# Expert stage in another order, expert choice from logits, and query normalisation on ScalarE, in a one-core layer kernel

## The edit

In attention Q_NORM, the product of a head's softmax query with the reciprocal of its sum, moves from VectorE (one product of 128x1024) to ScalarE (eight of 128x128), and all the lists of attention are in another order. In the expert stage:

- the two best experts are found among the logits; the probabilities of the two are worked out in a step of their own, WEIGH, for both batches at once, behind slot 6 of batch 0
- RU 0 to 3 stand ahead of SCATTER 0; their low halves and those of SU and SD are GpSimd's, those of RU 4 to 7 VectorE's; the down weights are requested before the second half of up
- turning, logits and routing of batch 1 and SCATTER 1 stand ahead of all slots
- statistics of the first layer norm in two halves; block 1 is turned through the two y banks

```diff
-        "Q_MAX": ..., "Q_NORM": {"q_dve": 1},
+        "Q_MAX": ..., "Q_NORM": {"q_act": 1},
...
+                if name == "Q_NORM":                                   # ScalarE
+                    after(act, "q_pool", ("Q_GATE", step[1]))
+                    after(act, "q_dve", ("Q_GATE", step[1]))
+                    for i in range(NT):
+                        last = act.activation(q_soft[:, i, :], q_soft[:, i, :], ACT.Identity, scale=q_rec[:, i:i + 1])
+                    last.then_inc(sems["q_act"], 1)
...
-                if name == "Q_NORM":                                   # VectorE
-                    dve.tensor_tensor(q_soft[:, :, :], q_soft[:, :, :], bcast(q_rec), ALU.mult).then_inc(sems["q_dve"], 1)
...
-POOL_LOTS = 6
+POOL_LOTS = 4
...
-    plan = [("STAT",), ("DEV",), ("LN", 0), ("GATE",), ("X1", 0), ("LN", 1), ("X1", 1), ("LOGITS", 0), ("LOGITS", 1), ("BACK", 0), ("BACK", 1),
-            ("ROUTE", 0, 0), ("SU", 0), ("SU", 1), ("ROUTE", 0, 1), ("SU", 2), ("SD",), ("UP", 0, 0), ("ROUTE", 0, 2), ("UP", 0, 1), ("ORDER",), ("RANK", 0), ("ROUTE", 0, 3),
-            ("DOWN", 0, 0), ("SCATTER", 0), ("RU", 0), ("UP", 0, 2), ("DOWN", 0, 1), ("RU", 1), ("UP", 1, 0), ("DOWN", 0, 2), ("RU", 2), ("SHARED", 0),
-            ("RU", 3), ("UP", 1, 1), ("DOWN", 1, 0), ("RU", 4), ("RU", 5), ("UP", 1, 2), ("LN", 2), ("RU", 6), ("LN", 3), ("DOWN", 1, 1), ("RU", 7), ("DOWN", 1, 2), ("SHARED", 1),
-            ("RD", 0), ("RD", 1), ("RD", 2), ("RD", 3)]
-    plan += slots(0, {0: [("X1", 2)], 1: [("X1", 3)], 2: [("LOGITS", 2)], 3: [("LOGITS", 3), ("BACK", 2)], 4: [("BACK", 3), ("ROUTE", 1, 0)], 6: [("ROUTE", 1, 1)],
-                      8: [("ROUTE", 1, 2)], 9: [("RANK", 1)], 10: [("ROUTE", 1, 3), ("SCATTER", 1)]})
+    plan = [("STAT", 0), ("DEV", 0), ("LN", 0), ("GATE",), ("LN", 1), ("SU", 0), ("STAT", 1), ("DEV", 1), ("X1", 0), ("SU", 1), ("TURN", 1), ("LOGITS", 0), ("SU", 2),
+            ("LOGITS", 1), ("BACK", 0), ("SD",), ("BACK", 1), ("ROUTE", 0, 0), ("ORDER",), ("RU", 0), ("UP", 0, 0), ("RU", 1), ("RANK", 0), ("ROUTE", 0, 1), ("RU", 2), ("RU", 3),
+            ("UP", 0, 1), ("DOWN", 0, 0), ("SCATTER", 0), ("LN", 2), ("LN", 3), ("UP", 0, 2), ("DOWN", 0, 1), ("RU", 4), ("UP", 1, 0), ("RU", 5), ("DOWN", 0, 2),
+            ("SHARED", 0), ("RU", 6), ("UP", 1, 1), ("DOWN", 1, 0), ("RU", 7), ("RD", 0), ("UP", 1, 2), ("DOWN", 1, 1), ("X1", 2), ("LOGITS", 2), ("DOWN", 1, 2), ("SHARED", 1),
+            ("RD", 1), ("X1", 3), ("LOGITS", 3), ("BACK", 2), ("BACK", 3), ("RD", 2), ("ROUTE", 1, 0), ("RANK", 1), ("RD", 3), ("ROUTE", 1, 1), ("SCATTER", 1)]
+    plan += slots(0, {6: [("WEIGH",)]})
...
-    return step in (("SU", 0), ("SU", 1)) or step[0] == "RD" or (step[0] == "RU" and step[1] >= POOL_LOTS)
+    return step[0] == "RD" or (step[0] == "RU" and step[1] >= POOL_LOTS)
...
+            upto(sp, "w_low_pool", ("SD",))
+            sp.dma_start(rd_raw, down_d).then_inc(in_rd, 16)
             upto(sp, "w_low_pool", ("RU", E // 2 - 1))
             upto(sp, "w_high", ("RU", E // 2 - 1))
             sp.dma_start(ru_raw[1], up_d[:, 1, :, :]).then_inc(in_ru, 16)
-            upto(sp, "w_low_pool", ("SD",))
-            upto(sp, "w_low", ("SU", 1))
-            sp.dma_start(rd_raw, down_d).then_inc(in_rd, 16)
...
                 if step[2] == 0:                                       # ROUTE on VectorE
-                    upto(dve, "logits", ("BACK", 2 * b + 1))
-                    dve.tensor_reduce(top[:, part], of_batch(logits), AX.X, ALU.max).then_inc(r, 1)
...
-                    for j in range(part.start, part.stop):
-                        last = dve.max(best[:, j, :], prob[:, j, :])
+                    for i in (2 * b, 2 * b + 1):
+                        dve.wait_ge(S["logits"], reached[("BACK", i)]["logits"])
+                        for j in tiles_at(i):
+                            last = dve.max(best[:, j, :], logits[:, j, :])
...
+                if name == "WEIGH":
+                    dve.tensor_tensor(prob[:, :, :], logits[:, :, :], best[:, :, 0:1].to_broadcast([P, B * NT, E]), ALU.subtract).then_inc(w, 1)
+                    dve.tensor_tensor(share[:, :, :], best[:, :, 0:K], best[:, :, 0:1].to_broadcast([P, B * NT, K]), ALU.subtract).then_inc(w, 1)
+                    dve.wait_ge(S["expo"], 1)
+                    dve.tensor_reduce(total[:, :], prob[:, :, :], AX.X, ALU.add).then_inc(w, 1)
+                    dve.reciprocal(inv[:, :], total[:, :]).then_inc(w, 1)
+                    dve.tensor_tensor(share[:, :, :], share[:, :, :], inv[:, :].unsqueeze(2).to_broadcast([P, B * NT, K]), ALU.mult).then_inc(w, 2)
```

More of the change, by code:

```diff
@@ L538, in handle @@
                 if name == "QG_TURN":
-                    after(pe, "q_dve", ("Q_NORM", step[2]))
+                    after(pe, "q_act", ("Q_NORM", step[2]))
                     transposes(q_soft, step[1], bank, full)
@@ L1012, in expert_counts @@
     if name == "ROUTE":
-        return [{"route": 2, "expo": 1}, {"route": 4}, {"route": 4}, {"route": 9}][step[2]]
+        return [{"route": 5}, {"route": 9}][step[2]]
     return {
-        "STAT": {"stat": 1}, "DEV": {"dev": 1, "dev_inv": 2}, "LN": {"ln": 1}, "X1": {"c_full": 2, "x1_high": 2, "x1_low": 2},
+        "STAT": {"stat": 1}, "DEV": {"dev": 1, "dev_inv": 2}, "LN": {"ln": 1}, "X1": {"c_full": 2, "x1_high": 2, "x1_low": 2}, "WEIGH": {"weigh": 6, "expo": 2},
+        "TURN": {"first_full": 2, "x1_high": 2, "x1_low": 2},
         "GATE": {"gate_high": 1, "gate_low": 1}, "LOGITS": {"c_full": 1, "logits_moved": 1}, "BACK": {"c_full": 1, "logits": 1},
@@ L1034 @@
     "c": {"X1": ("x1_low", 2), "LOGITS": ("logits_moved", 1), "BACK": ("logits", 1), "RANK": ("route", 1), "T2": ("h_low", 1)},
-    "y": {"DOWN": ("y_done", 2), "SDOWN": ("s_out", 1)},
+    "y": {"TURN": ("x1_low", 2), "DOWN": ("y_done", 2), "SDOWN": ("s_out", 1)},
 }
@@ L1089, in experts @@
         std_all, rstd_all, shift_all = (sb(f"{n}_all", [P, B * NT]) for n in ("std", "rstd", "shift"))
-        top, total, inv = (sb(n, [P, B * NT]) for n in ("top", "total", "inv"))
+        total, inv = (sb(n, [P, B * NT]) for n in ("total", "inv"))
+        share = sb("share", [P, B * NT, K])
         logits, prob, best, place = (sb(n, [P, B * NT, E]) for n in ("logits", "prob", "best", "place"))
@@ L1135, in bank_free @@
                 if old[0] == "RANK":
-                    old = ("ROUTE", old[1], 3)
+                    old = ("ROUTE", old[1], 1)
                 pe.wait_ge(S[name], reached[old][name] - (parts - 1 - part))
@@ L1146, in tiles_of, with tiles_at, turn_of, turning @@
             return slice(i * UNIT, (i + 1) * UNIT)
+        def tiles_at(i):
+            return range(i * UNIT, (i + 1) * UNIT)
         def block_cols(i):
             return slice(i % 2 * QW, (i % 2 + 1) * QW)
+        def turn_of(i):
+            return ("TURN" if i == 1 else "X1", i)
+        def turning(step, c):
+            return bank_of("y" if step[0] == "TURN" else "c", step, c)
         def lot(step):
@@ L1232, in _ @@
                 name = step[0]
-                if name == "X1":
+                if name in ("X1", "TURN"):
                     i = step[1]
@@ L1236, in _ @@
                     for c in range(CT):
-                        bank_free(pe, "c", step, c)
+                        bank_free(pe, "y" if name == "TURN" else "c", step, c)
                         for j in range(UNIT):
-                            last = pe.transpose(bank_of("c", step, c)[:, j * P:(j + 1) * P], xs[:, i * UNIT + j, c * P:(c + 1) * P], ident[:, :])
-                        last.then_inc(S["c_bank_full"], 1)
+                            last = pe.transpose(turning(step, c)[:, j * P:(j + 1) * P], xs[:, i * UNIT + j, c * P:(c + 1) * P], ident[:, :])
+                        last.then_inc(S["first_full" if name == "TURN" else "c_bank_full"], 1)
                 if name == "LOGITS":
@@ L1243, in _ @@
                     upto(pe, "gate_low", ("GATE",))
-                    upto(pe, "x1_low", ("X1", i))
+                    upto(pe, "x1_low", turn_of(i))
                     bank_free(pe, "c", step)
@@ L1258, in _ @@
                     b = step[1]
-                    upto(pe, "route", ("ROUTE", b, 2))
+                    upto(pe, "route", ("ROUTE", b, 0))
                     upto(pe, "order_moved", ("ORDER",))
@@ L1302, in _ @@
                     if s == 0:
-                        upto(pe, "route", ("ROUTE", b, 3))
+                        upto(pe, "route", ("ROUTE", b, 1))
                         weight_ready(pe, ("RU", POOL_LOTS - 1))
+                        weight_ready(pe, ("RU", RU_LOTS - 1))
                         weight_ready(pe, ("RD", RD_LOTS - 1))
@@ L1336, in _ @@
                 if name == "DEV":
+                    part = slice(step[1] * NT, (step[1] + 1) * NT)
                     act.wait_ge(S["eps_set"], 1)
-                    upto(act, "stat", ("STAT",))
```

(101 more changed lines are left out.)

10 lines of the change are left out of this document (4 added, 6 removed), and 37 rows, old and new, of tables (SLOTS, START).

## The computation

```python
# B, T, C = 2, 1024, 256; attention H=16 heads, KV=4, D=128; experts E=8, K=2, I=176, shared IS=352
def attention(x):
    q, k, v = x @ Wq, x @ Wk, x @ Wv            # k, v repeated 4 times over heads
    qs, ks = softmax(q), softmax(k)             # over D
    gl = log_sigmoid(k) / 16
    S = S * exp(gl_t) + ks_t v_t^T;  o_gla_t = qs_t S          # scan over tokens
    y = softmax(causal(rope(q) rope(k)^T * D**-0.5)) v
    return (0.5 * y + 0.5 * o_gla) @ Wo
def ffn(x):
    probs = softmax(x @ gate_w.T)               # 8 experts
    topk_p, topk_i = top_k(probs, 2)
    h = silu(x @ w1[e].T) * (x @ w2[e].T)       # per expert
    y = sum over the two chosen e of topk_p * (h @ w3[e].T)
    return y + (silu(x @ sw1.T) * (x @ sw2.T)) @ sw3.T         # shared expert
x = layernorm(x + attention(x))
x = layernorm(x + ffn(x))
```

## The kernel as it stood

| what | us |
|---|---|
| median of three runs | 1328.98 (1325.96 to 1329.29) |
| the profiled execution | 1328.38, span 1326.3 |
| TensorE busy | 1201.9 (91%) |
| VectorE busy | 1038.5 (78%) |
| ScalarE busy | 850.8 (64%) |
| GpSimd busy | 871.8 (66%) |
| granted TensorE clock, mean | 0.963 of full |

### Its profile

One profiled execution on the slowest core, in us unless ns is written; L12 is line 12 of the kernel. 1 busy time (PEld: TensorE's weight loads), 2 busy tenths in 40 slices (PEclk: granted clock), 3 DMA queues, 4 the chain that ended last, 5 costly groups with the idle time before them and its releaser, 6 DMA issues. The chain is left out here.

```text
span 1326.3 us, 24262 instructions
## 1 busy us (share of the span) xinstructions
PE 1201.9 (91%) x7978; PEld 1084.2 (82%) x7978; DVE 1038.5 (78%) x2207; ACT 850.8 (64%) x2248; POOL 871.8 (66%) x716
## 2 busy tenths in 40 slices
PE   6699999999999999999999999999989764588993
PEld 5589889889988888899898989998889643488973
DVE  3898988889888998898889898989888651553646
ACT  5677677676767686778677867776766331454541
POOL 1687787787778777887788777877788316025222
PEclk9899999999999999999999999999999977698987
DMA  5000000020001000000300000000002002335432
GB/s 178 1 17 17 9 9 9 21 96 17 1 25 33 17 1 25 1 17 8 110 1 17 17 9 2 17 9 9 5 6 81 2 6 90 97 114 159 147 96 71
DMA packets 36779, 51.95 MB, mean 39 GB/s; under 512 B 6139, under 2 KB 30587, under 8 KB 36219
## 3 DMA queue, kind: packets, MB, share of 16 engines
q1 hardware_dynamic: 33587, 42.02, 10.1%
q0 software_dynamic: 3072, 8.39, 2.0%
HBM read 38.08 MB, written 18.35 MB: 43 GB/s over the span
## 5 line engine op out<-in xcount | busy, mean ns | idle before, releaser
L919 POOL TENSOR_TENSOR probs<-probs,row_rec 128x128 f32<-128x128 f32 (+7 forms) x256 | 322.0, 1266 | 77.0 <-DVE row_rec L846 74.4
L924 POOL TENSOR_TENSOR pt_l<-pt_full,pt_h 128x512 fp32r<-128x512 f32 (+3 forms) x256 | 266.2, 1048 | 123.9 <-ACT pt_h L718 123.3
L707 ACT ACTIVATE probs<-s_bank,row_negmax 128x128 f32<-128x128 f32 (+7 forms) x256 | 189.3, 740 | 50.6 <-DVE row_negmax L841 49.6
L841 DVE CUSTOM_DVE_ANT_0 s_bank<-s_bank,causal 128x128 f32<-128x128 f32 (+7 forms) x256 | 192.0, 758 | 26.9 <-PE s_bank L552 26.8
L564 PE MATMUL ring<-ident,probs 128*128 128x128 f32 x1152 | 175.7, 274 | 3.0 <-DVE q_tl L751 0.7
L718 ACT ACTIVATE pt_h<-pt_full 128x512 fp32r<-128x512 f32 (+3 forms) x256 | 118.1, 467 | 80.6 <-DVE pt_full L783 75.3
L783 DVE TENSOR_TENSOR pt_full<-ring,tri 128x512 f32<-128x512 f32 (+3 forms) x256 | 121.5, 483 | 44.7 <-PE ring L571 44.2
L564 PEld LDWEIGHTS ring<-ident,probs 128*128 128x128 f32 x1152 | 136.3, 141 | 18.9 <-issue 3.1
L583 PE MATMUL o_bank<-pt_h,v_h 128*128 128x512 f32 (+3 forms) x384 | 146.2, 381 | 5.9 <-POOL pt_l L924 3.6
L552 PE MATMUL s_bank<-k_th,q_th 128*128 128x384 f32 (+5 forms) x384 | 144.4, 376 | 6.0 <-ACT probs L707 4.6
L583 PE MATMUL o_bank<-pt_l,v_h 128*128 128x512 f32 (+3 forms) x384 | 133.2, 347 | 0.0
(11 more groups left out here) (228 smaller groups left out, 3546.1 us busy)
## 6 DMA issues: line engine op xcount, KB each, us to landing
rows<-in_slots SPq DMA_DIRECT2D x46, 128.0 KB, 2.3
out_slots<-y_rows SPq DMA_DIRECT2D x46, 128.0 KB, 1.7
w_room<-in_L_attn_Wo_dram SPq DMA_DIRECT2D x16, 256.0 KB, 2.7
w_room<-in_L_attn_Wq_dram SPq DMA_DIRECT2D x7, 512.0 KB, 3.7
k_room<-in_up_dram SPq DMA_DIRECT2D x2, 1408.0 KB, 7.6
k_room<-in_xt_dram SPq DMA_DIRECT2D x8, 256.0 KB, 3.9
xs<-_attn_hidden_states_dram SPq DMA_DIRECT2D x1, 2048.0 KB, 9.1
in_slots<-_attn_hidden_states_dram SPq DMA_DIRECT2D x2, 896.0 KB, 10.1
```

What stands on the lines that cost most here:

```text
L707: act.activation(in_halves(probs[i], i, (i + 1) * P // 2), in_halves(s_bank[t % 2], i), ACT.Exp, scale=-1.0, bias=neg_max[:, i:i + 1], acc ...
L841: dve.tensor_tensor_reduce(scores, scores, mask, -1.0, 3e38, ALU.add, ALU.min, neg_max[:, i:i + 1]).then_inc(sems["row_max"], 1)
L919: pool.tensor_tensor(probs[i][:, :], probs[i][:, :], row_rec[:, i:i + 1].to_broadcast([P, (i + 1) * P]), ALU.mult).then_inc(sems["norm"], 1)
L924: pool.tensor_tensor(pt_l[:, n % RING, a:], pt_full[:, full_place(step), a:], pt_h[:, n % RING, a:].bitcast(F32), ALU.subtract).then_inc(s ...
```

## Timing with the edit

New time over old: 0.9743, so faster.

The changed kernel takes 1294.26 us (median of four runs, 1290.65 to 1297.21) against 1328.96 us for the kernel before (median of four, 1325.96 to 1329.29). The ratio is 0.9743, 95% interval 0.9714 to 0.9771: faster by 34.7 us. The profiled execution took 1297.21 us, span 1295.2 us, so its distances can be 3 us longer than the median's.

A forecast was written before the change was run, and what follows sets the result against it. TensorE was taken to bound attention, and a chain of dependences the expert stage behind it. Sum: 1329 - 22 (opening) - 10 (batch 0's slots) - 3 (attention) = 1294 us, range 1280 to 1309.

The forecast's parts named there:

- The main cause: Expert stage, scatter end to first slot: 29.5 us chain, about 6 without weights; splitting the first half ahead hides load and conversions.
- The opening of the slots: Expert stage before batch 0: first slot at 1124 instead of 1146.5 us, second routing adding some 11 us; gain 22 us.
- The chain without the second routing: Expert stage: weights split early and scatters starting 8 us earlier would alone open the slots near 1115 us.
- Batch 0's slots: The 23 slots of batch 0: 56 instead of 66.6 us without second batch's turns, logits and routing; 10 us gained.
- Attention: Attention: VectorE loses 32 products, ScalarE gains 256 short ones; TensorE idles only 41.6 us, so 3 us gained.
- strongest opposite: Attention: eight ScalarE products per head delay exponentials, costing TensorE 35 us, cancelling the gain: 1329 us; within 0.3% given 0.02.
- The rest: Expert stage after batch 0's slots: batch 1 and the tail stay as they are, no gain.

## Afterwards

### Why the prediction was right, and which terms were off

**The main cause, forecast and measured.** The kernel before could not open its slots until a serial chain behind the sixteen scatters had run: 6.5 us of low halves on GpSimd, the load of the other half of the up weights (7 us), and the conversions and low halves on ScalarE and VectorE, 29.5 us in all. The prediction said that taking the first half's split out of that chain would open the slots earlier, and it did. With only that order changed in the kernel before (first half split ahead of the scatters, down weights requested first), the kernel took 1306.8 us: 21 of the 34.7 us. With the split ahead alone and the down weights still requested behind the up weights, it took 1317.3 us, 10.8 us gained, and the scatters were stretched from 24.1 to 34.2 us. The order of the two loads is thus part of the cause; the prediction did not name it. The down weights requested first and nothing else was not run. Nor is the split ahead of the scatters the only cure: the kernel after with the split back behind them, and the second half split last of all, took 1291.3 us, because there the chain runs beside the routing of batch 1.

**The longest wait was not the main cause.** TensorE stood 26.5 us behind ScalarE, which waited in order for the load. With this block removed and the down weights requested first, the split still behind the scatters, the kernel took 1320.6 us, 7 us less. The time from the last scatter to the first slot fell by 11 us (29.5 to 18.5), of which the scatters gave 5 back; what was left was the low halves, the load and the conversions in a row.

**The opening of the slots.** The prediction put the first slot at 1124 us, the routing of batch 1 coming last; it came at 1124.16, with that routing last. The path was right, the agreement of the two times is luck. The 1124 us were reckoned with attention ending as in the kernel before, and attention's 3 us were taken off separately in the sum. Counted from the start of the expert stage, then, 1124 - 1059.35 = 64.7 us were forecast, and 67.3 were measured: the opening gained 19.9 us (87.2 to 67.3) where 22 were forecast. One term was missing: VectorE's small steps of the first routing ran into GpSimd's subtractions and lost 5.1 us (next section but one). Whether that is what made the opening 2.6 us late is open. In the kernel with those subtractions behind the scatters the first routing ended 4.6 us earlier against the stage's start and the second 3.7 us earlier, but 3.3 us of low halves then stood behind the second, and the opening was 68.0 us.

**The chain without the second routing.** The prediction said that without the second routing the slots would open near 1115 us, 55.7 us behind the stage's start. With turning, logits and routing of batch 1 back among the slots they opened after 58.5 us. Its parts were these: the scatters started 26.5 us behind the stage's start (33.6 in the kernel before, so 7.1 us earlier and not 8), they took 26.7 us and not 24.1, and from their end to the first slot there were 5.3 us and not 6. The scatters' length is the part that was taken over unchanged and was not.

**Batch 0's slots.** 56 us were forecast instead of 66.6, and 57.3 were measured (1124.16 to 1181.44). The gain is real in this stretch and bought by the stretch ahead: with turning, logits and routing of batch 1 put back among the slots the kernel took 1293.5 us, the same time. So of the 22 and 10 us that the prediction gave to the opening and to these slots, nothing clear of the spread comes from the new place of the second routing. What lasts is the order of the weights (21 us) and, between the kernel with only that order (1306.8 us) and the kernel after with the second routing put back (1293.5 us), another 13.3 us: 3.8 of them attention's, and about 9.5 from the choice from logits and the reordered head of the stage together. These two were not run apart; what they did together shows in the first scatter, 26.5 us behind the stage's start where it was 37.9 with only the weights' order changed.

**Attention.** 3 us were forecast, out of the 41.6 us in which TensorE idled there. With the old attention put back the kernel took 1298.0 us, 3.8 us more, and in the traces of the eight kernels the expert stage starts 2.2 to 5.9 us earlier with the new attention. The size held; its source did not. From the start to its last product of attention TensorE idles 44.1 us in the kernel after (1053.80 less 1009.68 busy), no less than the 41.6 before; what fell is its busy time, 1014.7 to 1009.7 us for the same 6864 products, and why is not shown. The 256 products on ScalarE last 392 ns each and keep it busy about 78 us, as neighbours overlap; its whole busy time grew by 58.1 us and VectorE's fell by 48.7. The delay of exponentials that the strongest opposite priced at 35 us did not come: TensorE's waits for ScalarE's probabilities fell from 4.6 to 2.2 us. Whether the engine or the new order of the lists gave the gain was not tried.

**The rest.** Batch 1 and the tail were forecast unchanged; 108.5 and 109.1 us were measured.

**The sum.** 1294 us were forecast and 1294.26 measured, closer than the terms are. In the two traces the forecast's 22, 10 and 3 us, 35 in all, came out as 19.9 (opening), 9.3 (batch 0), 2.5 (attention) and -0.6 (rest), 31.1 in all. The medians differ by 34.7 because the profiled execution of the kernel after was 3 us above its median, and its four executions spread over 6.6 us. What held is the mechanism, the chain behind the scatters and the second routing in its place, and each term within about 3 us.

### What to carry to other kernels

Ask of every prefetch whose room must first be emptied which engine empties it, and what stands ahead of that work in its list; here sixteen indirect transfers of 24 us stood ahead of 6.5 us of work that a load waited for. Look for the cause at the last thing that the blocked stage needs, not at the longest wait: here removing a wait of 26.5 us, with one load requested earlier, gave 7 us. When two fixes hide the same chain, do not count both: with the second routing ahead of the slots, the split of the weights ahead of the scatters (1294.3 us) was worth no more than the one behind them (1291.3 us). And work that moves across a boundary has to be counted on both sides: the second routing made the slots of batch 0 shorter and the opening longer, for the same total.

### What the runs showed of the hardware

**Tiny VectorE instructions waited for whole GpSimd instructions.** In the kernel after, the comparison `over`, the product `pairs` and the scaling `tiles_base` of the first routing took 1.76, 1.30 and 1.32 us beside GpSimd's three subtractions (1076.08 to 1081.15), and 0.29, 0.23 and 0.17 us in the second routing, where GpSimd was idle. The reductions between them kept their 0.29 and 0.22 us. The timeline of VectorE after:

```profile
1076.16 1.76 DVE L1462 TENSOR_TENSOR over<-rank,row 128x128 f32<-128x128 f32 x1
1077.95 0.29 DVE L1465 TENSOR_REDUCE tiles_of<-over 128x8 f32<-128x128 f32 x1
1078.28 1.30 DVE L1467 TENSOR_TENSOR pairs<-row,tiles_of 128x64 f32<-128x64 f32 x1
1079.61 0.22 DVE L1469 TENSOR_REDUCE tiles_starts<-pairs 128x8 f32<-128x64 f32 x1
1079.86 1.32 DVE L1471 TENSOR_SCALAR tiles_base<-tiles_starts 128x8 f32<-128x8 f32 x1
...
1120.51 0.29 DVE L1462 TENSOR_TENSOR over<-rank,row 128x128 f32<-128x128 f32 x1
```

With the two steps `chosen` (1.77 instead of 0.36 us) that is 5.1 us on the first routing. The Trainium skill, "SBUF — State Buffer", section "SBUF: two separate sides", says that VectorE and GpSimd share one port pair as an exclusive lock held for a whole instruction, taken by VectorE instructions with two SBUF inputs or in a two-port mode. The trace agrees: the two-input instructions and the scaling wait, each to about the end of one subtraction of 1.69 us, and the one-input reductions between them do not.

**Scatters waited for VectorE.** The issue of one indirect transfer takes GpSimd 0.96 us as a rule. In the traces of the eight kernels, the first of each series (1.15 us) left aside, 31 of the 120 scatters of batch 0 took more than 1.05 us, and each of the 31 ended 0.83 to 0.85 us behind the end of a VectorE subtraction with both inputs in SBUF, one that makes low halves. One of them in the kernel after, VectorE and then GpSimd:

```profile
1094.61 0.88 DVE L1532 TENSOR_TENSOR ru_l<-k_room,ru_h 128x704 fp32r<-128x704 f32 x1
```

```profile
1094.69 1.65 POOL L1635 DMA_INDIRECT in_slots<-xs,row_i  x1 [2.04 <-issue]
```

Against four such instructions back to back, 4.6 us of down weights, the price varied: 5.43 us for one scatter in the kernel before with only the first split ahead of the scatters, 3.71 us for one in the kernel before with the second half split last and the down weights requested first, and 1.44 and 1.95 us for two in the kernel before with the first split ahead and the down weights requested first, where the first scatter got through between two of the four. The same page of the Trainium skill, section "Who interferes with whom", says that a `tensor_tensor` did not stall a transfer issued from GpSimd in a probe, and gives as an inferred reason that it takes only the read side of the pair. The traces here do not agree, and they decide: all 31 stretched scatters end behind a `tensor_tensor`.

**Scatters pause.** Of sixteen scatters two were preceded by a pause of 2.0 to 2.6 us where the others have 0.30, in all eight kernels; one such pause was 5.81 us, in the kernel before with only the first split ahead of the scatters. Its cause was not tried.
